# A state-space block with routed experts: the first convolution on VectorE, the scale and shift awaited alone, and a root placed between gathers

## What was changed

Four edits. In round -1 VectorE computes the convolution in one multiplication and three fused multiply-adds, and GpSimd leaves it out. GpSimd's first scaling of h waits for a count of the set-up semaphore that is reached when scale and shift are made, no longer for the end of all gate arithmetic. In round -1 ScalarE loads its exponential table at step 4 alone, not again at steps 10 and 14, and GpSimd makes dtx and the first two tiles of B rows at step 9, ahead of the norm's root. In the rounds with gathers the last two of the eight move from step 6 to step 8, so that the root of o (step 7) stands before them.

```diff
@@ -502,6 +502,7 @@
 
         CONSTS = 3 + 1 + 3
         CLIPPED = 3 + 1 + 5 + E + 2 + E * PER + TILES + 1
+        SCALED = CLIPPED + 3
 
         @block.gpsimd
         def _(pool):
@@ -548,9 +549,16 @@
                 if i == 1:
                     last.then_inc(rows_done[half], 1)
 
-            def gather(q, i):
-
-                for j in range(NT):
+            def make_dtx(q):
+
+                pool.wait_ge(dt_done, q + 1)
+                if q >= 1:
+                    pool.wait_ge(work_full, work_count("dtx1", q - 1))
+                nc.gpsimd.tensor_tensor(dtx[:, :], dt[:, q % 2, :], xs[:, :], ALU.mult).then_inc(dtx_done, 1)
+
+            def gather(q, i, tiles=range(NT)):
+
+                for j in tiles:
                     nc.gpsimd.indirect_dma_start(
                         yg[:, i, j, :], None, slots_out[q % 2][:, :],
                         bass.IndirectOffsetOnAxis(ap=place[:, q % 2, i * NT + j:i * NT + j + 1], axis=0))\
@@ -563,7 +571,7 @@
                     if k == 0 and scan:
                         b_tile(1, 0, c)
                         b_tile(1, 1, c)
-                    if k == 1 and prep:
+                    if k == 1 and prep and c >= 0:
 
                         q = c + 1
                         pool.wait_ge(work_read, work_count("xc", c))
@@ -610,6 +618,7 @@
                         if later or q >= 2:
                             pool.wait_ge(work_read, work_count("proj", c))
                         settle()
+                        pool.wait_ge(h_done, q + 1)
                         nc.gpsimd.tensor_tensor(h_res[:, q % 2, :].rearrange("p (j d) -> p j d", j=NT), h[:, 0:NT, :],
                                                 out_b_row[:, :, :].broadcast_to([P, NT, D]), ALU.add).then_inc(h_res_done, 1)
                     if k == 6 and moe:
@@ -620,10 +629,16 @@
                         if q >= 1:
                             pool.wait_ge(final_step, 2 * q)
                         gather(q, 0)
-                        gather(q, 1)
+                        gather(q, 1, range(0, NT // 2))
                     if k == 7 and post:
                         q = c - 1
                         inverse_root(mv2[:, :, 1], ve2, rstd2, NT, mv2_done, ve2_done, rstd2_done, q, NT)
+                    if k == 8 and moe:
+                        gather(c - 3, 1, range(NT // 2, NT))
+                    if k == 9 and c == -1:
+                        make_dtx(0)
+                        b_tile(0, 0, 0)
+                        b_tile(0, 1, 0)
                     if k == 9 and ffn:
                         q = c - 2
                         pool.wait_ge(x2_step, 3 * (q + 1))
@@ -648,29 +663,25 @@
                             nc.gpsimd.tensor_tensor(x2[:, :, :], o[:, :, :], x_res[:, :, :], ALU.add).then_inc(x2_step, 1)
                     if k == 10 and norm:
                         inverse_root(mv1[:, :, 1], ve1, rstd1, NT + 1, mv1_done, ve1_done, rstd1_done, c + 2, NT + 1)
-                    if k == 10 and prep:
+                    if k == 10 and prep and c >= 0:
                         b_tile(0, 0, c + 1)
                     if k == 11 and norm:
 
                         q = c + 2
                         if c == -2:
-                            settle()
+                            pool.wait_ge(set_up, SCALED)
                         pool.wait_ge(xn_done, (NT + 1) * (q + 1))
                         nc.gpsimd.tensor_tensor(h[:, :, :], h[:, :, :], scale_a[:, :, :].broadcast_to([P, NT + 1, D]),
                                                 ALU.mult).then_inc(h_scaled, 1)
                         pool.wait_ge(h_scaled, q + 1)
                         nc.gpsimd.tensor_tensor(h[:, :, :], h[:, :, :], shift_a[:, :, :].broadcast_to([P, NT + 1, D]),
                                                 ALU.add).then_inc(h_done, 1)
-                    if k == 11 and prep:
-                        q = c + 1
-                        pool.wait_ge(dt_done, q + 1)
-                        if later or q >= 1:
-                            pool.wait_ge(work_full, work_count("dtx1", c))
-                        nc.gpsimd.tensor_tensor(dtx[:, :], dt[:, q % 2, :], xs[:, :], ALU.mult).then_inc(dtx_done, 1)
+                    if k == 11 and prep and c >= 0:
+                        make_dtx(c + 1)
                     if k == 12 and post:
                         q = c - 1
                         inverse_root(mv3[:, :, 1], ve3, rstd3, NT, mv3_done, ve3_done, rstd3_done, q, NT)
-                    if k == 12 and prep:
+                    if k == 12 and prep and c >= 0:
                         b_tile(0, 1, c + 1)
                     if k == 13:
                         if post:
@@ -902,7 +913,7 @@
                     if k == 15 and norm:
                         full("turn", c)
                         nc.scalar.activation(h_t[:, 0:TOK], work[:, :], ACT.Copy).then_inc(work_read, 1)
-                    if k in EXP_TABLE_AT and (prep or post or ffn):
+                    if k in EXP_TABLE_AT and (c >= 0 or prep and k == EXP_TABLE_AT[0]):
                         exp_table()
                     for at, half, lag, n0, n1 in DECAYS_AT:
                         if at == k and (prep if lag else scan):
@@ -1027,6 +1038,20 @@
 
             def full(name, c):
                 dve.wait_ge(work_full, work_count(name, c))
+
+            def first_convolution():
+
+                dve.wait_ge(work_read, work_count("xc", -1))
+                nc.vector.tensor_scalar(cv[:, :], xc[:, 0:TOK], conv_w_sb[:, 0:1], None, ALU.mult).then_inc(conv_step, 1)
+                for tap in range(1, K):
+                    dve.wait_ge(conv_step, 2 * tap - 1)
+                    if tap == K - 1:
+                        dve.wait_ge(work_read, work_count("xc_next", -1))
+                    nc.vector.scalar_tensor_tensor(out=cv[:, :], in0=xc[:, tap * NB:tap * NB + TOK],
+                                                   scalar=conv_w_sb[:, tap:tap + 1], in1=cv[:, :],
+                                                   op0=ALU.mult, op1=ALU.add).then_inc(conv_step, 2)
+                dve.wait_ge(conv_step, 2 * K - 1)
+                nc.vector.tensor_scalar(xc[:, 0:2 * NB], xc[:, TOK:TOK + 2 * NB], 0.0, None, ALU.add).then_inc(conv_step, 1)
 
             def c_diagonal(half):
 
@@ -1172,6 +1197,8 @@
                             dve.wait_ge(conv_step, 2 * K * q)
                         nc.vector.tensor_scalar(xc[:, 2 * NB + TOK:], work[:, 0:NB], in_b_sb[:, 0:1],
                                                 edge[:, :, q], ALU.add, ALU.mult).then_inc(work_read, 1)
+                    if k == 1 and c == -1:
+                        first_convolution()
                     if k == 2 and ffn:
                         take_counts(c - 2)
                     if k == 2 and post:
```

## The program it belongs to

```python
h = _layernorm(x) * (1 + ca) + sa
xc, z = split(h @ in_proj_w.T + in_proj_b)
xs = silu(depthwise_conv(xc, conv_w, K=4) + conv_b)
A = -exp(clip(A_log, -5, 2))
Bm, Cm = xs @ B_w.T + B_b, xs @ C_w.T + C_b
dt = clip(softplus(xs @ dt_w.T + dt_b), 0.001, 0.2)
for t in range(256):
    state = clip(state * exp(dt_t * A) + dt_t * B_t * x_t, -10, 10)
    y_t = einsum('bn,bdn->bd', C_t, state)
o = (y * silu(z)) @ out_w.T + out_b + h
x = x + ga * (ln_g * layernorm(o) + ln_beta)
h2 = _layernorm(x) * (1 + cb) + sb
x = x + gb * (shared_ffn(h2) + top2_experts(h2))
```

## Where the time went without the edit

| | before |
|---|---|
| median of 3 runs | 1241.31 us (1238.6 to 1241.8) |
| the profiled execution, its own time | 1244.29 us |
| its span in the profile | 1242.6 us |
| mean granted TensorE clock | 0.988 |
| TensorE matmul busy (PE) | 1138.6 us, 92% |
| VectorE busy (DVE) | 1000.9 us, 81% |
| ScalarE busy (ACT) | 814.6 us, 66% |
| GpSimd busy (POOL) | 784.8 us, 63% |
| line 554, gathers of yg | 112 of 953 ns; idle time before them 39.4 us |
| line 769, loads of ScalarE's table | 52 of 1283 ns |

### One profiled run, no edit

How to read it: one execution, slowest core, us unless ns; L and a number is a source line. 1 busy time by engine, 2 the same in 40 slices (tenths; PEclk the granted TensorE clock), 3 DMA queues, 4 the chain that set the end, 5 groups by cost and what they waited for, 6 DMA issues and landing times.

```text
span 1242.6 us, 36174 instructions
## 1 busy us (share of the span) xinstructions
PE 1138.6 (92%) x13748; PEld 899.2 (72%) x13748; DVE 1000.9 (81%) x2536; ACT 814.6 (66%) x1654; POOL 784.8 (63%) x715
## 2 busy tenths in 40 slices
PE   2398989999999999999999989999999999999998
PEld 1176666878778687878778777877868787777876
DVE  4278889898988889797988879888888989787753
ACT  1674837776777777676667757677776767664432
POOL 2634365678686767677686767867676777636350
PEclk9999989999999999999999989999999999999999
DMA  4000003325143443424243432424443332424600
GB/s 124 18 2 11 2 19 102 111 67 158 51 142 105 135 113 122 114 76 133 71 135 112 133 104 76 147 60 131 118 135 104 124 113 72 126 72 135 184 23 14
DMA packets 129341, 117.83 MB, mean 95 GB/s; under 512 B 13712, under 2 KB 97424, under 8 KB 129168
## 3 DMA queue, kind: packets, MB, share of 16 engines
q1 hardware_dynamic: 120704, 100.14, 26.8%
q0 software_dynamic: 7168, 14.69, 3.8%
q10 hardware_dynamic: 1296, 0.68, 0.3%
HBM read 88.20 MB, written 27.26 MB: 93 GB/s over the span
## 4 chain that ended last, share of the span: by engine, by line
PE 54%; POOL 18%; DVE 13%; issue 10%; ACT 2%; SPq 0%; DMA 0%; DVEq 0%; POOLq 0%; ACTq 0%
PE scan_ps L1436 12%; PE scan_ps L1456 10%; POOL yg L554 7%; POOL slots_in L603 7%; PE up_ps L1586 7%; PE work L1543 7%; PE y_ps L1475 6%; PE work L1482 4%; DVE scan_ps L1052 3%; PE scan_ps L1645 3%; DVE state L1061 2%; PE work L1504 1%; PE scan_ps L1630 1%; PE up_ps L1630 1%; POOL h_res L613 1%
## 5 line engine op out<-in xcount | busy, mean ns | idle before, releaser
L783 ACT ACTIVATE decay<-dt,neg_a 128x256 f32<-128x256 f32 x1024 | 425.2, 498 | 1.1 <-DVE dt L1091 0.5
L1052 DVE TENSOR_TENSOR scan_ps<-scan_ps,state 128x512 f32<-128x512 f32 x512 | 332.5, 693 | 62.7 <-PE scan_ps L1436 59.9
L1061 DVE TENSOR_SCALAR state<-scan_ps 128x512 f32<-128x512 f32 x512 | 328.8, 683 | 66.7 <-PE scan_ps L1456 64.0
L1436 PE MATMUL scan_ps<-ident,decay 128*128 128x128 f32 x2048 | 300.9, 285 | 47.4 <-DVE state L1061 39.6
L1436 PEld LDWEIGHTS scan_ps<-ident,decay 128*128 128x128 f32 x2048 | 227.3, 143 | 105.9 <-DVE state L1061 81.9
L1456 PEld LDWEIGHTS scan_ps<-dtx_tok,b_rows 32*128 32x128 f32 x4096 | 168.6, 187 | 82.3 <-DVE scan_ps L1052 59.7
L1456 PE MATMUL scan_ps<-dtx_tok,b_rows 32*128 32x128 f32 x4096 | 220.2, 298 | 8.6 <-DVE scan_ps L1052 8.5
L1475 PE MATMUL y_ps<-state,c_diag 128*32 128x128 f32 x4096 | 165.5, 279 | 0.0
L603 POOL DMA_INDIRECT slots_in<-h,place x112 | 111.2, 993 | 69.1 <-issue 43.9
L795 ACT ACTIVATE hid<-up_ps 128x512 f32<-128x512 f32 (+1 forms) x140 | 77.7, 575 | 86.2 <-PE up_ps L1586 64.1
L543 POOL TENSOR_TENSOR b_rows<-b_tok,row_mask 128x1024 f32<-128x1024 f32 x64 | 121.4, 1909 | 18.7 <-PE scan_ps L1456 18.7
(11 more groups left out here) (188 smaller groups left out, 1548.7 us busy)
## 6 DMA issues: line engine op xcount, KB each, us to landing
w_batch<-in_w_ffn SPq DMA_DIRECT2D x210, 256.0 KB
xg<-slots_in SPq DMA_DIRECT2D x42, 256.0 KB
slots_out<-yo SPq DMA_DIRECT2D x42, 256.0 KB, 3.2
x_in<-in_x SPq DMA_DIRECT2D x64, 64.0 KB, 2.3
x_res<-in_x SPq DMA_DIRECT2D x64, 64.0 KB, 3.2
out_y<-base SPq DMA_DIRECT2D x64, 64.0 KB, 1.8
xg<-slots_in SPq DMA_DIRECT2D x14, 192.0 KB
slots_out<-yo SPq DMA_DIRECT2D x14, 192.0 KB, 2.1
```

What stands on the lines that cost most here:

```text
L783: nc.scalar.activation(decay[:, groups, n, :], dt[:, q % 2, tokens].rearrange("p (g b) -> p g b", b=BQ), ACT.Exp, scale=neg_a[:, n:n + 1]) ...
L1052: nc.vector.tensor_tensor(half_of(i), half_of(i), rows_of_state(k + 1, i), ALU.mult).then_inc(decayed, 1)
L1061: nc.vector.tensor_scalar(rows_of_state(k, i), half_of(i), -CLIP, CLIP, ALU.max, ALU.min).then_inc(state_done, 1)
L1436: last = nc.tensor.matmul(scan_ps[:, g // 2, g % 2 * D:(g % 2 + 1) * D], decay[:, at // BQ, :, :].rearrange("p n b -> p (n b)"), ident[:, ...
```

## Measured

Run time went down by 2.6%.

The changed kernel takes 1208.16 us (median of 4 runs, 1205.6 to 1208.5) against 1239.95 us before, on the same chip: 31.8 us less, a ratio of 0.974 (95% interval 0.972 to 0.976). The profiled execution took 1205.61 us, its span is 1203.9 us, 38.7 us under the span of before.

A forecast was written before the change was run, and what follows sets the result against it. The prediction saw two limits: the serial path ahead of the scan and step 9 of each round, where TensorE runs dry. About 10 us once plus 33 us over 13 rounds gave 1198 us, between 1182 and 1224.

The forecast's parts named there:

- VectorE no longer waits for the root, and TensorE's idle time vanishes: Step 9 of each round: root some 2.5 us earlier, so VectorE's 1.84 us wait and TensorE's 1.69 us idle time should go.
- The normalising of o may be slower beside the late gathers: Rounds with gathers: if the two late gathers hold VectorE up by 3 us a round, 39 us come back, ending at 1270 us.
- The clock drop costs another 1.6 us a round: After TensorE's idle time, granted clock falls to 0.64 of full speed, so its next work costs about 1.6 us more.
- The 33 us for the rounds: Gain taken from 1.7 to 3.3 us in each of 13 rounds with gathers, 22 to 43 us in all.
- About 10 us ahead of the scan: Serial chain ahead of the scan: earlier scaling, convolution on VectorE and fewer table loads save about 10 us, once.
- The convolution: Ahead of the scan: four VectorE operations end near 32.1 us, where GpSimd's convolution ended at 36.80; 4.7 us saved.
- the two loads of ScalarE's table: Ahead of the scan: loads of 1.28 us each go, 2.5 us saved if dtx is ready early.
- The earlier start of h: Ahead of the scan: multiply by the scale no longer waits for all gate arithmetic; about 3 us saved, not 3.7.

## Review

### Why the prediction was right, and which terms were too large

The kernel went from 1239.95 to 1208.16 us; 1198 was forecast, with 1182 to 1224 as the range. Direction and mechanism held. The main cause is the root of o: with two of eight gathers moved behind it, and nothing else changed, the kernel took 1217.6 us for 1241.6, 24 us of about 32; with the edits ahead of the scan alone it took 1233.5 us, 8 us less.

- *VectorE no longer waits for the root, and TensorE's idle time vanishes.* Right in nearly all rounds. In the trace before, TensorE stood idle 0.95 to 3.12 us ahead of the decay turns of step 10 in each of the 13 rounds with gathers, 22.0 us in sum; after, 0.40 and 0.47 us are left ahead of them in two of these rounds, and at most 0.25 us in the others. (In one round VectorE still waits 1.51 us for the root, and 1.65 us of idle time stand two steps later.) That the root's time counts shows best with GpSimd's next addition moved out of the way: with all gathers ahead of the root VectorE waited 1.83 us for it and the kernel gained 9.3 us; with one gather moved behind it the wait was 0.60 us and the gain 25.9 us. Holding the root back by two needless operations, with the gathers still late, brought the time to within 2.3 us of before, but that does not settle it: most of what a round lost there stood behind the root of another norm, which was held back with it.
- *The normalising of o may be slower beside the late gathers: the strongest way to a slower kernel.* It happened in one round of 13: there it took 2.78 us. In one more it took 1.25 us, in all others 1.11 us, faster than 2.08 before, when it ran beside an addition on GpSimd. With only one gather moved it took 2.88 us, since one operation was held until that addition had ended, and the kernel took 1230.9 us; with the addition moved away as well, it took 1.25 us and the kernel 1219.3 us. So the change works through two things at once, the earlier root and the addition that no longer meets the normalising. The prediction named that addition, but counted the wait alone.
- *The clock drop costs another 1.6 us a round: the term that was mis-sized.* The 33 us for the rounds were 24. The granted clock did fall to about 0.6 of full speed behind the idle time, to the lower of its two levels, 1.2 and not 2.4 GHz, for part of the stretch, but only in 5 of the 13 rounds of the trace: there a group of 16 expert products took 2.9 to 3.6 us, and 1.95 in the others. In a round at 432 us the clock stayed at 1.00 behind 1.41 us of idle time. A round without a fall went from 69.9 to 68.4 us, 1.5 us; one with a fall from 71.4, 3.0 us. The profiled execution of before, from which the term was read, took 1244.3 us, where the median was near 1240.
- *About 10 us ahead of the scan.* 9.1 us in the trace, and 8.1 us (4 to 10) as measured alone. The convolution gave 4.3 us (4.7 forecast), and the stretch behind it 3.1 us, of which the two loads of ScalarE's table are 2.6 (2.5 forecast). The earlier start of h gave 1.7 us and not 3: while GpSimd added the shift to h, a gate operation on VectorE with both inputs in SBUF took 1.65 us, not 0.30, and TensorE waits for the end of the gates.

The Trainium skill, "SBUF — State Buffer", section "Who interferes with whom", says that a VectorE instruction in a mode that uses two ports, which `tensor_scalar` can enter, contends with GpSimd for a pair of ports that the two share: "Whoever issues first gets the shared pair for the whole instruction; the other fully blocks". The trace of before agrees for the normalising, though no run shows which mode it ran in: its first operation began 0.05 us behind GpSimd's addition and took 1.30 us, where one took 0.34 us undisturbed.

```profile
359.77 1.26 POOL L631 TENSOR_TENSOR base<-base,x 128x512 f32<-128x512 f32 x1
359.82 1.30 DVE L985 TENSOR_SCALAR o<-o,mv,rstd 128x128 f32<-128x128 f32 x1 [1.84 <-POOL rstd L533]
```

Of a VectorE instruction with two SBUF inputs, such as the gate operation, the same section of the Trainium skill says that it contends with a GpSimd instruction that reads SBUF; the trace agrees (1.65 us for 0.30).

What stays open: the traces show single executions, and the share of rounds with a clock fall differs from one to the next, so the split of the 24 us into idle time and clock is that of one trace. Why the clock fell in 5 rounds and not in the others, behind idle times of about the same length, no run shows.

### What to carry to other kernels

A small operation that another engine waits for should not stand behind a row of long issues in an in-order program, if the issues can be split around it; look in the timeline for the engine that waits and count what it holds up in turn. Check also what the waiting engine will then run beside: here a second operation of GpSimd, right behind the first, decided whether under half the gain came (10.8 us) or all of it (25.9 us). A cost that follows an idle time only in some rounds should be counted in the rows of all rounds before it is multiplied by their number.

### What the runs showed of the hardware

With one gather moved, a VectorE operation that began beside the gather's issue on GpSimd was held through the addition that GpSimd started 0.75 us after it, 2.11 us instead of 0.34. Beside two gathers with a pause of 0.3 us between them, the four operations of the normalising took 1.11 us in sum; in the one round where the last of them ran into the addition, 2.78 us. Three fused multiply-adds of 128x512 float32 took 0.76 us each on VectorE, where GpSimd's pair of multiplication and addition had taken 1.04 and 1.27 us.
